# Column marks in one VectorE comparison, scaled by ScalarE; half of q placed by ScalarE; the overflow product behind the projections; the combining additions spread otherwise

### What does this kernel compute?

```python
# attention L0, one head: M=64 slots, DK=64, DV=128
z = cumlogsumexp(s); g = exp(shift(z) - z); p = exp(s - z)
hk = hk * g_t + k_t[..., None] * p_t          # over time
okT = einsum('bhk,bhkm->bhm', q_t * scale, hk)
pvT = softmax(okT)
hv = hv * g_t[..., None] + p_t[..., None] * v_t
ovT = einsum('bhm,bhmv->bhv', pvT, hv)
o = rms(ovT) * g_norm_weight * silu(x @ Wg);  out = o @ Wo
# experts L0
probs = softmax(x @ gate_w.T); topk_w, topk_idx = top_k(probs, 8)
out += sum over the 8 chosen e of topk_w * (silu(x @ w1_e) * (x @ w3_e)) @ w2_e
```

### Which lines change?

The column marks of a tile are made by VectorE in one comparison of 128x1024, next to the row marks, and ScalarE multiplies them in place by the token's number. The first half of q is placed by ScalarE in the prologue and in each pair. The small product that tests for overflow stands behind the transposes of pv and no longer ahead of the projections. The marks of the first two tiles are made ahead of the clips of s. The 32 additions of a combining pair stand in other places: 5 in the first half, 3 behind it, 8 ahead of the gates, 4 behind them and 12 in the second half; before, it was 4, 4 and 24. The rename of a semaphore is left out.

```diff
@@ -50,7 +50,7 @@
 SHARED = 2 * SH
 
 
-USES = [("tr", 8, "A"), ("v", 4, "A"), ("s", 2, "D"), ("k", 2, "A"), ("q", 2, "D"), ("pvT", 2, "D"),
+USES = [("tr", 8, "A"), ("v", 4, "A"), ("s", 2, "D"), ("k", 2, "A"), ("q", 1, "A"), ("q1", 1, "D"), ("pvT", 2, "D"),
         ("oT", 4, "D"), ("wo", 4, "D"), ("g", 4, "D")]
 LAST_USES = [("tr", 8, "A"), ("v", 4, "A"), ("pvT", 2, "D"), ("oT", 4, "D"), ("wo", 4, "D"), ("g", 4, "D"),
              ("oT_end", 4, "D"), ("wo_end", 4, "D")]
@@ -67,7 +67,7 @@
 FIRST_USE, TAKEN_BY = laid_out(USES)
 LAST_FIRST, LAST_TAKEN_BY = laid_out(LAST_USES)
 NG, NGD, NGA = len(TAKEN_BY), TAKEN_BY.count("D"), TAKEN_BY.count("A")
-PRO, PRO_D, PRO_A = 6, 4, 2
+PRO, PRO_D, PRO_A = 6, 3, 3
 PASSES = ((1, 0), (0, 1), (0, 0))
 
 
@@ -486,14 +486,6 @@
                                          bass.IndirectOffsetOnAxis(ap=idx[0:HC, 2 * n + h:2 * n + h + 1], axis=0)
                                          ).then_inc(s_xg[n % RING], 16)
 
-            def mark_columns(c):
-                if c >= 2:
-                    pool.wait_ge(s_list0, c - 1)
-                for k in range(TOP0):
-                    last = g.tensor_scalar(col_hot0[:, c % 2, k, :], upto128[:], col_at[:, c, k:k + 1], token_f[:, c:c + 1],
-                                           ALU.is_equal, ALU.mult)
-                last.then_inc(s_colhot, 1)
-
             def gather_results(t, k):
                 if t >= 2 and k % 4 == 0:
                     pool.wait_ge(s_cadd, TOP0 * (t - 2) + k + 5)
@@ -508,9 +500,6 @@
                     split_lo(wqks_sb, wqks_hi, wqks_lo, 3)
                 keep_e(pair)
                 if pair.first:
-                    pool.wait_ge(s_slot, 1)
-                    for c in range(TT):
-                        mark_columns(c)
                     scale_wo(pair)
                     pool.wait_ge(s_idx, 1)
                     pool.wait_ge(s_xnd, 16)
@@ -624,7 +613,7 @@
                     pe.wait_ge(s_gD if who == "D" else s_gA, value)
                 else:
 
-                    pe.wait_ge(s_gD, pair.at(NGD, PRO_D - 1 + n))
+                    pe.wait_ge(s_gD if n else s_gA, pair.at(NGD, PRO_D) if n else pair.at(NGA, PRO_A))
 
             def split_product(o, terms):
                 for i, (lhs, rhs) in enumerate(terms):
@@ -659,7 +648,7 @@
 
             def fill_lists(c):
                 pe.wait_ge(s_rowhot, c + 1)
-                pe.wait_ge(s_colhot, c + 1)
+                pe.wait_ge(s_colid, c + 1)
                 for k in range(TOP0):
                     last = mm(GU[0:HC, 0:P], row_hot0[:, c % 2, k, :], col_hot0[:, c % 2, k, :],
                               start=c == 0 and k == 0, stop=c == TT - 1 and k == TOP0 - 1)
@@ -793,9 +782,6 @@
                         rank_in_lists()
 
 
-                if pair.first:
-                    pe.wait_ge(s_flag, 1)
-                    mm(bank[6][0:1, 0:1], over_p[:, 0:1], ones[:, 0:1], start=True, stop=True).then_inc(s_flag, 1)
                 pe.wait_ge(s_wl, pair.at(2, 2))
                 for i in range(4):
                     n = pair.use("v", i)
@@ -821,6 +807,8 @@
                         last = tr(G[n % 2][:, c * P:(c + 1) * P], pv[:, 4 * i + c, :], ident[:])
                     last.then_inc(s_gfull, 1)
                 if pair.first:
+                    pe.wait_ge(s_flag, 1)
+                    mm(bank[6][0:1, 0:1], over_p[:, 0:1], ones[:, 0:1], start=True, stop=True).then_inc(s_flag, 1)
 
                     for n in range(pair.use("oT"), pair.use("g")):
                         g_free(pair, n)
@@ -1070,6 +1058,13 @@
                              made).then_inc(done, 1)
 
 
+            def place_q(wait, bk):
+                act.wait_ge(s_gfull, wait)
+                for h in range(2):
+                    r = slice(64 * h, 64 * h + 64)
+                    last = A(qbd[r, 0:4, h, :], bk[r, :].rearrange("p (c t) -> p c t", c=4), ACT.Copy, scale=0.125)
+                last.then_inc(s_gA, 1)
+
             act.wait_ge(s_wqks, 16)
             copy(wqks_hi[:], wqks_sb[:]).then_inc(s_wh, 1)
             transposed_tokens(0, xnT0)
@@ -1078,6 +1073,8 @@
             for hf in range(2):
                 act.wait_ge(s_gfull, 3 + hf)
                 copy(kT[:, hf * HALF:(hf + 1) * HALF], G[hf][:]).then_inc(s_gA, 1)
+            act.wait_ge(s_c, 13)
+            place_q(5, G[0])
             act.wait_ge(s_sh, 1)
             A(prob[:], left[:], ACT.Exp).then_inc(s_ex, 1)
             act.wait_ge(s_wvg, 16)
@@ -1092,6 +1089,11 @@
                 if n >= 2:
                     act.wait_ge(s_gus, n - 1)
                 copy(xgT[:, n % 2, :, :], XT[:, 0:KD * CAP].rearrange("p (k t) -> p k t", k=KD)).then_inc(s_Te, 1)
+
+            def number_columns(c):
+                act.wait_ge(s_colhot, c + 1)
+                marks = col_hot0[:, c % 2, :, :]
+                A(marks, marks, ACT.Copy, scale=token_f[:, c:c + 1]).then_inc(s_colid, 1)
 
             def silu_s(n):
                 act.wait_ge(s_gus, n + 1)
@@ -1138,11 +1140,16 @@
                     copy(v_sb[:, 2 * i:2 * i + 2, :], G[n % 2][:].rearrange("p (a b) -> p a b", a=2)).then_inc(s_gA, 1)
                 act.wait_ge(s_sub, pair.at(1, 1))
                 A(pv[:], ok[:], ACT.Exp).then_inc(s_pv, 1)
+                if pair.first:
+                    for c in range(2):
+                        number_columns(c)
                 if not pair.last:
                     for hf in range(2):
                         n = pair.use("k", hf)
                         act.wait_ge(s_gfull, pair.full(n))
                         copy(kT[:, hf * HALF:(hf + 1) * HALF], G[n % 2][:]).then_inc(s_gA, 1)
+                    n = pair.use("q")
+                    place_q(pair.full(n), G[n % 2])
 
                     act.wait_ge(s_gD, pair.taken(pair.use("s", 1))[1])
                     act.wait_ge(s_eb, pair.at(1, 1))
@@ -1168,6 +1175,8 @@
                     if c < TT - 1:
                         state(7 + c, sv_sb[:], ST[:, 0:D])
                     expert_back(8 + c)
+                    if pair.first and c < TT - 2:
+                        number_columns(c + 2)
 
             for off in range(NP):
                 body(Pair(off))
@@ -1360,8 +1369,7 @@
             lg = bank[3][:].rearrange("p (c e) -> p c e", c=TT)
             link(V.tensor_reduce(rmax[:], lg, AX, ALU.max))
             V.tensor_tensor(left[:], lg, wide(rmax[:], E0), ALU.subtract).then_inc(s_sh, 1)
-            for hf in range(2):
-                place_q(5 + hf, G[hf], hf)
+            place_q(6, G[1], 1)
             for c in range(2, TT):
                 reciprocal_z(c)
 
@@ -1410,9 +1418,11 @@
                     link(V.tensor_tensor(comb0[:], picked, comb0[:], ALU.subtract))
                     V.tensor_reduce(over_p[:], comb0[:].rearrange("p c e -> p (c e)"), AX, ALU.max).then_inc(s_flag, 1)
 
-            def mark_rows(c):
+            def mark(c):
                 if c >= 2:
                     dve.wait_ge(s_list0, c - 1)
+                V.tensor_tensor(col_hot0[:, c % 2, :, :], upto128[:].unsqueeze(1).broadcast_to([P, TOP0, P]),
+                                wide(col_at[:, c, :], P), ALU.is_equal).then_inc(s_colhot, 1)
                 V.tensor_tensor(row_hot0[:, c % 2, :, :], upto128[:, 0:HC].unsqueeze(1).broadcast_to([P, TOP0, HC]),
                                 wide(row_at0[:, c, :], HC), ALU.is_equal).then_inc(s_rowhot, 1)
 
@@ -1498,6 +1508,8 @@
                     dve.wait_ge(s_out, pair.at(16, c + 1))
                     V.tensor_tensor(ok[:, c, :], OUT[:, 0:P], ker[:, c, 2, :], ALU.mult).then_inc(s_okD, 1)
                     expert_back(c)
+                    if pair.combine and c >= 3:
+                        add_results(c - 3, 1)
                     if pair.first:
                         choose(c)
                     if pair.off == 1:
@@ -1511,8 +1523,12 @@
                 slots = ok[:].rearrange("p c (h m) -> p (c h) m", h=2)
                 link(V.tensor_reduce(mx[:], slots, AX, ALU.max))
                 V.tensor_tensor(slots, slots, wide(mx[:], 64), ALU.subtract).then_inc(s_sub, 1)
+                if pair.first:
+                    dve.wait_ge(s_slot, 1)
+                    for c in range(2):
+                        mark(c)
                 if pair.combine:
-                    add_results(0, TOP0 // 2)
+                    add_results(5, 3)
                 if not pair.last:
                     for hf in range(2):
                         n = pair.use("s", hf)
@@ -1523,9 +1539,8 @@
                 link(V.tensor_reduce(sm[:], pv[:].rearrange("p c (h m) -> p (c h) m", h=2), AX, ALU.add))
                 link(V.reciprocal(rs[:], sm[:]))
                 if not pair.last:
-                    for hf in range(2):
-                        n = pair.use("q", hf)
-                        place_q(pair.full(n), G[n % 2], hf)
+                    n = pair.use("q", 1)
+                    place_q(pair.full(n), G[n % 2], 1)
                 for i in range(2):
```

(14 more changed lines are left out.)

### What does the profiler show before the change?

The page is one execution under the profiler, slowest core; times in us unless marked ns, Lnnn a source line. Parts: engine busy times, 40 slices in busy tenths (PEclk is TensorE's granted clock), DMA queues, the critical chain, the costliest instruction groups (busy, mean ns, idle before and its releaser), DMA issues.

```text
span 1117.4 us, 16557 instructions
## 1 busy us (share of the span) xinstructions
PE 959.9 (86%) x5540; PEld 822.4 (74%) x5540; DVE 697.8 (62%) x1421; ACT 372.0 (33%) x1111; POOL 464.5 (42%) x451
## 2 busy tenths in 40 slices
PE   4867579899999989999998998788659679999997
PEld 3665467698788968877897877666448678887786
DVE  5856268654654476465546646667666867655697
ACT  2212122143234314422521342231315645553221
POOL 3143972055024404521460127274510476662770
PEclk9988689999899999999999998999967689999999
DMA  5100022065036405621650332121147145675441
GB/s 191 34 1 1 0 60 78 18 186 179 29 89 188 135 1 166 180 66 47 201 168 24 94 103 87 33 74 55 56 159 309 47 130 180 183 153 123 145 137 38
DMA packets 63334, 115.91 MB, mean 104 GB/s; under 512 B 9489, under 2 KB 36242, under 8 KB 63250
## 3 DMA queue, kind: packets, MB, share of 16 engines
q1 hardware_dynamic: 47890, 77.06, 21.2%
q0 software_dynamic: 15360, 37.77, 13.3%
HBM read 88.57 MB, written 26.22 MB: 103 GB/s over the span
## 4 chain that ended last, share of the span: by engine, by line
PE 63%; DVE 22%; POOL 6%; issue 4%; ACT 3%; DMA 1%; DVEq 0%; POOLq 0%
PE bank L631 11%; PE bank L685 7%; PE bank L718 6%; PE bank L693 5%; PE bank L1025 4%; PE bank L741 4%; POOL col_hot L493 3%; PE bank L882 3%; PE bank L1038 3%; PE bank L783 2%; PE bank L707 2%; DVE pbd L1534 2%; DVE qbd L1341 2%; PE bank L786 2%; PE bank L857 2%
## 5 line engine op out<-in xcount | busy, mean ns | idle before, releaser
L485 POOL DMA_INDIRECT room<-xn_rows,idx x128 | 119.8, 936 | 321.3 <-PE bank L675 297.1
L579 POOL DMA_INDIRECT xn<-xn_rows,row_of x80 | 85.5, 1069 | 43.6 <-PE bank L1015 29.9
L685 PE MATMUL bank<-xgT,room 128*128 128x192 f32 x512 | 94.8, 329 | 0.0
L685 PEld LDWEIGHTS bank<-xgT,room 128*128 128x128 f32 x512 | 88.0, 193 | 5.1
L500 POOL DMA_INDIRECT room<-y_rows,row_i x64 | 64.5, 1007 | 55.7 <-DVE acc L1491 36.1
L1474 DVE TENSOR_TENSOR masked<-bank,causal 128x256 f32<-128x256 f32 x128 | 53.5, 420 | 50.1 <-PE bank L741 49.8
L1155 ACT ACTIVATE th<-bank 128x512 f32<-128x512 f32 x32 | 19.1, 598 | 168.6 <-PE bank L631 168.6
L493 POOL TENSOR_SCALAR col_hot<-upto,col_at,token_f 128x128 fp32r<-128x128 f32 x64 | 53.2, 844 | 49.9 <-PE bank L664 25.1
L1025 PE MATMUL bank<-wres,room 128*128 x320 | 67.7, 335 | 5.6 <-ACT room L1251 5.6
L1430 DVE COPY y_sb<-bank 96x512 f32<-96x512 f32 x64 | 43.9, 686 | 40.4 <-PE bank L693 40.4
L693 PE MATMUL bank<-room,hT_s 128*96 128x256 f32 x256 | 67.2, 385 | 0.3 <-DVE hT_s L1425 0.3
(11 more groups left out here) (295 smaller groups left out, 2593.7 us busy)
## 6 DMA issues: line engine op xcount, KB each, us to landing
room<-in_w SPq DMA_DIRECT2D x64, 384.0 KB, 3.8
y_rows<-y_sb SPq DMA_DIRECT2D x64, 192.0 KB, 2.2
wres<-in_w SPq DMA_DIRECT2D x4, 2560.0 KB, 19.7
y_rows<-room SPq DMA_DIRECT2D x80, 128.0 KB, 2.6
wvg_sb<-in_wvg SPq DMA_DIRECT2D x8, 512.0 KB, 5.7
wqks_sb<-in_wqks SPq DMA_DIRECT2D x8, 384.0 KB, 5.4
wst<-in_wsw SPq DMA_DIRECT2D x8, 384.0 KB, 3.0
xn_rows<-xn SPq DMA_DIRECT2D x2, 1024.0 KB, 11.7
```

The lines of the kernel that those rows point to most:

```text
L485: g.indirect_dma_start(xg[0:HC, n % RING, h, :], None, xn_rows, bass.IndirectOffsetOnAxis(ap=idx[0:HC, 2 * n + h:2 * n + h + 1], axis=0)). ...
L579: g.indirect_dma_start(bx[:, n % RX, :], None, xn_rows1, bass.IndirectOffsetOnAxis(ap=row_of[:, n:n + 1], axis=0)).then_inc(s_bx[n % RX], 16)
L685: last = mm(GU[:, gu * CAP:(gu + 1) * CAP], wex[:, n % RING, w:w + P], xgT[:, n % 2, k, :], start=k == 0, stop=k == KD - 1)
```

### What were the times without the change?

| what | value |
|---|---|
| time, median of 3 | 1118.06 us (1117.82 to 1123.58) |
| profiled execution | 1119.16 us, span 1117.4 us |
| granted TensorE clock, mean | 0.931 |
| busy: PE / DVE / ACT / POOL | 959.9 / 697.8 / 372.0 / 464.5 us |
| chain that ended last: PE / DVE / POOL | 63% / 22% / 6% |

### What was predicted before the run?

GpSimd's column marks were taken to bound the first pair's second half, VectorE the later stretches. Terms -13, -3, -2, -7 and -2 summed to -27, 1091 us; 2 us kept back gave 1093, range 1080 to 1107.

### Did it help?

The kernel now needs 1.2% less time.

The changed kernel takes 1107.14 us, median of 4 (1105.66 to 1107.5), against 1120.82 us (1117.82 to 1125.53) of the kernel before in the same comparison: ratio 0.9876, 95% interval 0.9845 to 0.9908, 13.7 us less. The profiled span falls from 1117.4 to 1103.9 us.

What follows compares the result with a forecast made beforehand.

Steps and rivals of the forecast that it cites:

- The marks: First pair's second half: GpSimd's column marks are the bound; 3.7 us a tile after the change, about 29 us for 43, -13.
- the two buffers: First pair's marking tiles: the ring of two buffers adds a little to VectorE's 3.5 us, so 3.7 us a tile.
- the last two tiles: First pair's second half: 3.7 us a tile for six tiles and less for the last two, about 29 us in all.
- The order ahead: Ahead of the first pair's marking stretch: projections start earlier, -3 us; two row marks leave their place at 85.60, -2.
- Half of q to ScalarE: Later pairs: VectorE places q and pbd without a gap; half of q leaves, -1.3 us in six pairs, -7 with some loss.
- The additions: Two combining pairs: 12 of 24 additions leave the loop, eight more stand ahead of it; -2 us in all.
- The credit: Combining pairs' second half: 12 of 24 additions of 0.5 us leave a loop that VectorE bounds, -6 us a pair.
- The charge: Combining pairs: eight more additions between the first half and the loop cost +4 us a pair.
- The side warned of: Slower case: VectorE bounds marking tiles at over 6.6 us, additions cost some 5 us a pair; about 1125 us; slower 0.02.

### Why was the prediction right in direction and wrong in size?

The forecast was 1093 us from a sum of -27 us; 1107.14 us was measured, 13.7 us less than before. The main cause of the outcome: making the column marks on VectorE and ScalarE takes some 20 us off the first pair (with the marks given back to GpSimd pair 1 started at 139.2 us instead of 119.2), and the moved additions give about 10 us back (on the kernel before, moving them alone cost 11.1 us).

**The marks, right and too small.** The prediction named GpSimd as the bound of the first pair's second half and counted -13 us, a stretch of 29 us at 3.7 us a tile in place of 43, which by these figures is -14. The stretch is 23.5 us at 3.14 us a tile. VectorE's four instructions of a tile took 0.41, 0.94, 1.16 and 0.94 us, 3.45 in all and close to the 3.5 counted, but each starts some 0.08 us ahead of the recorded end of the one before, and the two buffers add nothing that shows. The rest of the gap is in what was counted for the last two tiles, and in a stretch taken as 43 us where it was 44. From the end of the gates to pair 1 the traces show 44.3 us before and 23.7 after, -20.6. TensorE, which had waited for marks at a granted clock of 0.75, now ran at 1.00 and was busy 19.61 us; the 26.65 us it was busy at the old clock would not have fitted into the 23.5.

**The order ahead, size open.** The prediction counted -5 us for the earlier start of the projections and the row marks that left their place. The first pair's gates ended 3.6 us earlier, at 95.5 us for 99.1. But three more kernels with the same first pair ended them at 96.8, 98.8 and 100.0 us, and the kernel before with its additions moved at 100.5, so the ranges overlap and the size isn't shown.

**Half of q to ScalarE, wrong in size.** The prediction took for the bound VectorE's unbroken run from placing q to the end of pbd (the transposed softmax times the reciprocals, laid out for TensorE), and counted 1.3 us a pair, -7 in all, "with some loss where q's second half then comes late from TensorE". That loss was nearly everything: VectorE stands idle for 1.16 us until TensorE ends q's second half, and 0.3 us a pair is left, in each of pairs 1 to 6. TensorE was only that much ahead of VectorE there, so relieving VectorE gave no more. The Trainium skill's page Perfetto Trace Analysis, section Optimizing Scalar/DVE Operations, says that offloading work to Scalar may make sense if DVE is saturated; the trace agrees only in part, since VectorE had no gap in that stretch and the move was still worth no more than 0.3 us. What the whole time owes to q stays open: with both halves on VectorE the kernel took 1101.95 us, ratio 0.9837 with an interval of 0.9767 to 0.9907, which overlaps that of the change.

**The additions, the step that failed.** The prediction took the second halves of the combining pairs for loops "that VectorE bounds", gave them -6 us a pair for 12 additions fewer, charged +4 for eight more ahead of them, and came to -2 in all; the pairs grew by 10.6 us. The credit is what was wrong: VectorE did not bound the loop of pair 7 at all. A tile takes 2.47 us there, because TensorE may fill its output bank only after three reads by ScalarE. With the loop's 24 additions cut to a thirty-second of their width VectorE's work fell from 15.14 to 9.31 us and the loop stayed at 18.50 us; in pair 6, which has reciprocals too, 1.2 us came off. So the loop had hidden the additions, all of them in pair 7 and nearly all in pair 6, and the credit of 12 us for both pairs was worth 2 at most. With all 12 middle additions put back into the loop these pairs took 145.8 us for 160.8, and the kernel 1087.3 us.

The charge was too small as well. On the kernel before, moving the additions alone made the part from the end of pbd to the loop's first copy 5.6 and 7.0 us longer in the two pairs, for eight additions more of 0.5 us, where 4 were charged (between the halves as a whole it is seven more, as one behind the first half is gone). The four behind the gates are the dear ones. In the changed kernel's pair 7 they took 3.38 us, as one of them lasted 1.83 beside GpSimd's work; the mask that starts the loop came behind them, TensorE waited 4.27 us for it instead of 0.97, and its clock then stood at 0.50 for the first tile, 3.38 us for 2.47. The five additions put into the first half, which the prediction gave no price, cost nothing that shows: the part up to pbd got 0.3 to 1.0 us shorter.

**The side warned of.** The prediction's strongest way to a slower kernel, 1125 us, had the right pieces for the additions, some 5 us a pair with nothing given back by the loop, and the measured cost was 5.3. It tied them to marks of over 6.6 us a tile, which did not come. With the measured 10.6 us in place of the -2 the forecast would have been some 1105 us. That this is near the 1107 us measured is luck: the marks gave 7.6 us more than counted, and q some 5 less and the order ahead, as far as it shows, 1 less.

### What carries over to other kernels?

Before work is moved out of a loop, ask what ends the last wait of a tile: an engine that is busy for four fifths of the loop may still be hidden behind a round trip of two others (here 15.15 of 18.5 us), and then its work there is free, and costs its full time and more where nothing hides it. Count a relief only up to the next engine's finish: look when the operand of the next instruction was ready. And when one piece of a change is large and good, measure the small ones alone, since here moved additions ate 10.6 us of the 24 gained ahead of them.

### What did the runs show of the hardware beyond that?

VectorE's additions, 0.48 us in the median, can stretch when GpSimd works on tensors beside them: of the four from 768.17 us that took 3.38 us together, the one at 769.21 took 1.83, while GpSimd scaled the output weights from 769.70 to 770.75 us; the longest of the changed kernel took 3.40 us, beside two subtractions of GpSimd. The Trainium skill's page SBUF — State Buffer, section SBUF: two separate sides, describes the port pair that the two engines share as an exclusive lock of whichever starts first, for VectorE operations with two inputs in SBUF too when GpSimd's reads SBUF. The trace agrees in so far as the addition ended only after GpSimd's instruction had, by 0.29 us; as its recorded start was 0.49 us ahead of GpSimd's, the order of the two is not shown.

TensorE's granted clock in pair 7 of the changed kernel was 0.50 from 773.00 to 776.20 us, right behind a wait of 4.27 us, and 1.00 from there to the end of the loop. In the kernel before, where the wait at that place was 0.97 us, it was 1.00 all through the loop. The kernel before with its additions moved shows the drop again: a wait of 4.22 us, then a clock of 0.51 from 798.50 to 801.90 us. It cost 0.9 us each time.

The pairs 1 to 5, the same work in all kernels but for q, took 502.5 to 511.0 us in the profiled executions, and the granted clock in them went from 0.99 to 0.96. Thirteen executions of the kernel before in one comparison took 1115.63 us at a mean clock of 0.934 to 1128.63 us at 0.924, and its medians in the comparisons lay between 1118.06 and 1122.95 us. Differences of some us between two medians can come from that alone; the stretches of the traces tell the causes apart where the medians don't.
